# Two graph layers with layer norm: ScalarE squares node by node with row sums, and SyncE loads 12 of 16 blocks

### What does this kernel compute?

```python
def _L1_gnn_ref(x, edge_index, W, b):          # 100000 nodes, 64 features, 50000 edges
    row, col = (edge_index[0], edge_index[1])
    aggr = jax.ops.segment_sum(x[col], row, num_segments=x.shape[0])
    return jax.nn.relu(aggr @ W.T + b)
...
x = _layernorm(x + _L0_gnn_ref(x, ...), axis=-1)
x = _layernorm(x + _L1_gnn_ref(x, edge_index, L1_gnn_W, L1_gnn_b), axis=-1)

def _layernorm(x, axis=-1, eps=1e-05):
    m = jnp.mean(x, axis=axis, keepdims=True)
    v = jnp.var(x, axis=axis, keepdims=True)
    return (x - m) / jnp.sqrt(v + eps)
```

### What does the change do?

ScalarE squares the centred tile with 16 instructions, one per node of a partition, each of which also gives the sum over the 64 features (`accum_out`) into `zvar`. They are issued in three groups of 6, 4 and 6, one round later than the single square was, with the two relus between the groups. VectorE's reduction of the squares and its semaphore are gone. VectorE's add of x1 is put ahead of the scaling of the tile before, and the centring waits for all three groups of squares. SyncE loads 12 of 16 windows and ScalarE 4, all of them in one place behind the root.

```diff
-SP_WINDOWS = 9
+SP_WINDOWS = 12
+SQUARES = 3
...
-            def l1_square(t):
+            def l1_square(t, first, last):
                 act.wait_ge(zc_ready, t + 1)
-                act.activation(zsq, zc, ACT.Square).then_inc(zsq_ready, 1)
+                if t >= 1 and first == 0:
+                    act.wait_ge(zstd_ready, t)
+                for c in range(first, last):
+                    ins = act.activation(zsq[:, c, :], zc[:, c, :], ACT.Square, accum_out=zvar[:, c:c + 1])
+                ins.then_inc(zsq_ready, 1)
 
             def l1_deviation(t):
-                act.wait_ge(zvar_ready, t + 1)
+                act.wait_ge(zsq_ready, SQUARES * (t + 1))
...
-            windows_open(2)
-            windows(2, 0, 2)
             for t in range(STEPS):
+                if t >= 1:
+                    l1_square(t - 1, 0, 6)
+                l1_relu(t, 0)
+                if t >= 1:
+                    l1_square(t - 1, 6, 10)
+                l1_relu(t, 1)
+                if t >= 1:
+                    l1_square(t - 1, 10, TROWS)
+                    l1_deviation(t - 1)
                 if t + 2 < STEPS:
-                    windows(t + 2, 2, 4)
-                l1_relu(t, 0)
-                if t + 2 < STEPS:
-                    windows(t + 2, 4, 5)
-                l1_relu(t, 1)
-                if t + 2 < STEPS:
-                    windows(t + 2, 5, ACT_WINDOWS)
+                    windows_open(t + 2)
+                    windows(t + 2, 0, ACT_WINDOWS)
                 if t >= 1:
-                    l1_deviation(t - 1)
                     l1_store(t - 1)
-                l1_square(t)
-                if t + 3 < STEPS:
-                    windows_open(t + 3)
-                    windows(t + 3, 0, 2)
+            l1_square(STEPS - 1, 0, 6)
+            l1_square(STEPS - 1, 6, 10)
+            l1_square(STEPS - 1, 10, TROWS)
             l1_deviation(STEPS - 1)
...
-            def l1_centre(t):
+            def l1_add(t):
                 dve.wait_ge(x1_back[t % 2], 16 * (t // 2 + 1))
                 dve.tensor_tensor(z, gr_p, x1_in[t % 2], ALU.add).then_inc(z_ready, 1)
+
+            def l1_centre(t):
                 dve.wait_ge(z_ready, t + 1)
                 dve.wait_ge(gmean_ready, t + 1)
                 if t >= 1:
                     dve.wait_ge(z_done, t)
+                    dve.wait_ge(zsq_ready, SQUARES * t)
                 dve.tensor_tensor(zc, z, rows_b(gmean), ALU.subtract).then_inc(zc_ready, 1)
-
-            def l1_variance(t):
-                dve.wait_ge(zsq_ready, t + 1)
-                dve.tensor_reduce(zvar[:], zsq, AX_X, ALU.add).then_inc(zvar_ready, 1)
...
-                if t >= 1:
-                    l1_variance(t - 1)
                 if t < STEPS:
                     l1_mean(t)
+                    l1_add(t)
                 if t >= 1:
                     l1_scale(t - 1)
```

More of the change, by code:

```diff
@@ L406, in gnn_kernel @@
         z_ready, zc_ready, zsq_ready = sem("z_ready"), sem("zc_ready"), sem("zsq_ready")
-        zvar_ready, zstd_ready, zrstd_ready, z_done = sem("zvar_ready"), sem("zstd_ready"), sem("zrstd_ready"), sem("z_done")
+        zstd_ready, zrstd_ready, z_done = sem("zstd_ready"), sem("zrstd_ready"), sem("z_done")
         out_done = [sem(f"out_done{n}") for n in range(2)]
```

### What does the profiler show before the change?

One profiled execution on the slowest core, in us unless ns is written; L12 is line 12 of the kernel. 1 busy time (PEld: TensorE's weight loads), 2 busy tenths in 40 slices (PEclk: granted clock), 3 DMA queues, 4 the chain that ended last, 5 costly groups with the idle time before them and its releaser, 6 DMA issues.

```text
span 1873.5 us, 21524 instructions
## 1 busy us (share of the span) xinstructions
PE 1067.3 (57%) x4231; PEld 857.8 (46%) x4231; DVE 1367.0 (73%) x2251; ACT 670.3 (36%) x1433; POOL 1209.0 (65%) x1300
## 2 busy tenths in 40 slices
PE   0112567676676657666676666532457666666663
PEld 0001245454455445444554445421456666665663
DVE  9478657676776676677667666451799999889987
ACT  0000135554555455555545555420122222222222
POOL 0002677777777777777777777417777777777730
PEclk9999996566556665666666666555555555555555
DMA  5573455454445445544544454433767777777763
GB/s 111 165 276 138 154 182 166 135 160 148 132 148 156 140 134 155 157 131 140 160 145 134 146 162 126 147 104 73 161 181 189 190 197 197 188 191 196 195 166 94
DMA packets 226122, 293.74 MB, mean 157 GB/s; under 512 B 146681, under 2 KB 152278, under 8 KB 225771
## 3 DMA queue, kind: packets, MB, share of 16 engines
q1 hardware_dynamic: 119135, 175.25, 30.2%
q0 software_dynamic: 42336, 51.61, 14.0%
q10 hardware_dynamic: 64500, 65.36, 10.6%
HBM read 157.73 MB, written 137.01 MB: 157 GB/s over the span
## 4 chain that ended last, share of the span: by engine, by line
DVE 28%; POOL 19%; issue 18%; ACTq 10%; DMA 8%; PE 8%; ACT 5%; another core or an unknown queue 3%; SPq 1%; DVEq 1%; POOLq 0%
POOL ring L655 11%; POOL delta_table L659 8%; DMA ring<-edge_pairs,pair_idx 7%; ACTq L905 6%; PE p_rows L1039 4%; DVE pair_tile L1558 3%; DVE pair_tile L1553 3%; ACTq L434 3%; DVE feats L1324 3%; PE wide L1032 2%; DVE c_tile L1572 2%; DVE z_out L1572 2%; DVE K L1177 1%; DVE xsum L1342 1%
## 5 line engine op out<-in xcount | busy, mean ns | idle before, releaser
L655 POOL DMA_INDIRECT ring<-edge_pairs,pair_idx x392 | 379.1, 967 | 177.0 <-issue 117.4
L655 POOL DMA_INDIRECT ring<-xw_table,dst_idx x392 | 374.7, 956 | 172.9 <-issue 115.8
L659 POOL DMA_INDIRECT delta_table<-ring,row_idx x392 | 392.9, 1002 | 132.5 <-issue 106.7
L1032 PE MATMUL wide<-feats,w 96*128 96x512 f32 x196 | 194.6, 1095 | 273.6 <-DVE feats L1329 273.6
L786 ACT ACTIVATE wide<-pair_tile,xneg 128x64 f32<-128x64 f32 x720 | 178.3, 299 | 219.0 <-DVE xneg L1344 213.2
L1097 PE MATMUL wide<-pair_tile 128*128 128x64 f32 x800 | 177.2, 423 | 126.5 <-DVE pair_tile L1532 126.5
L1097 PEld LDWEIGHTS wide<-pair_tile 128*128 128x128 f32 x800 | 172.5, 332 | 132.2 <-DVE pair_tile L1532 132.2
L1097 PE MATMUL feat_banks<-pair_tile 128*128 128x64 f32 x768 | 170.1, 423 | 105.1 <-DVE pair_tile L1532 98.6
L1039 PEld LDWEIGHTS p_rows<-w,hidden_ring 128*128 128x128 f32 x784 | 193.0, 331 | 50.6 <-issue 50.6
L1097 PEld LDWEIGHTS feat_banks<-pair_tile 128*128 128x128 f32 x768 | 165.6, 332 | 109.6 <-DVE pair_tile L1532 103.0
L1032 PEld LDWEIGHTS wide<-feats,w 96*128 96x128 f32 x196 | 46.3, 294 | 361.0 <-DVE feats L1329 361.0
(11 more groups left out here) (249 smaller groups left out, 1680.5 us busy)
## 6 DMA issues: line engine op xcount, KB each, us to landing
delta_table<-c_tile SPq DMA_DIRECT2D x49, 512.0 KB, 2.7
pair_tile<-delta_table SPq DMA_DIRECT2D x49, 512.0 KB, 6.1
x_table<-pair_tile ACTq DMA_DIRECT2D x49, 512.0 KB, 3.8
pair_tile<-x_table SPq DMA_DIRECT2D x49, 512.0 KB
pair_tile<-in_x SPq DMA_DIRECT2D x48, 512.0 KB, 4.8
xw_table<-pair_tile SPq DMA_DIRECT2D x47, 512.0 KB, 2.8
pair_tile<-edge_rows SPq DMA_DIRECT2D x441, 32.5 KB
edge_rows<-ring POOLq DMA_DIRECT2D x49, 260.0 KB, 3.1
```

Source lines behind the costliest of these rows:

```text
L655: pool.indirect_dma_start(out=target, out_offset=None, in_=table, in_offset=bass.IndirectOffsetOnAxis(ap=at, axis=0)).then_inc(ready, 16)
L659: pool.indirect_dma_start(out=table, in_=source, in_offset=None, out_offset=bass.IndirectOffsetOnAxis(ap=at, axis=0), bounds_check=top, oo ...
L1032: pe.matmul(hid_p, w1[:], feats[n][:], start=True, stop=True).then_inc(hid_psum, 1)
```

### What were the times without the change?

| what | value |
|---|---|
| median of 3 runs | 1874.42 us (1874.35 to 1875.33) |
| profiled execution, its own time | 1875.46 us |
| its span | 1873.5 us |
| busy over the span: VectorE, GpSimd, TensorE, ScalarE | 1367.0, 1209.0, 1067.3, 670.3 us |
| VectorE busy from 1512.15 to 1831.86 us | 287.84 of 319.71 us |
| ScalarE busy in the same stretch | 74.43 us |
| relu of half a tile on ScalarE, 128x512 | 601 ns each |
| root on ScalarE, 128x16 | 308 ns each |
| GpSimd's 49 stores of sorted rows | first issued at 1277.9 us, last at 1795.8 us |

### Faster or slower?

The kernel now needs 3.6% more time.

The changed kernel took 1942.63 us in the median of 4 runs (1941.13 to 1944.04), the kernel before 1874.38 us: a ratio of 1.0361, 95% interval 1.0348 to 1.0374, so 68 us slower. The profiled execution's span is 1939.1 us.

The account below looks back on a forecast made before the run. ScalarE's loop, lengthened by 16 squares to about 12.3 us, was to set the second layer's round: 1.15 us more over 46 tiles, 53 us, plus 6 at the end, 1874 + 59, about 1933 us, range 1874 to 1985.

Parts of the forecast that it names:

- The 16 squares cost 0.42 us each, 6.7 us per tile.: On ScalarE, second layer: 16 squares of 64 elements with row sums, estimated 0.42 us each, 6.7 us in all.
- that loop of 12.3 us: ScalarE's loop: squares 6.7, relus 1.2, deviation 0.4, opening 0.4, four loads 3.0, store 0.6; 1.15 us more than before.
- SyncE's 12 loads take 8.4 us and its cycle is 11.1 us, the old round.: On SyncE: nine loads took 6.24 us, twelve need about 8.4, so its own cycle is about 11.1 us.
- the forecast's sum: The pieces of ScalarE's loop, squares, relus, deviation, opening, four loads and store with its wait, about 12.3 us.
- Little of VectorE's 1.21 us was on the path.: VectorE loses its 1.21 us sum of squares, which runs while ScalarE is loading, so little was on the path.
- The square chain adds 6 us at the end.: At the kernel's end, where no loads are left, the square chain adds another 6 us.
- The way to end not slower: Row sum free beyond 0.25 us, ScalarE's loop 9.6, SyncE's 11.1 sets the period: 1874 us; faster 0.08, within 0.2% 0.10.
- GpSimd's stores, 10.9 us apart: GpSimd's stores, 10.9 us apart, are a second floor for the first 35 tiles of the second layer.

### Why was the prediction right in its number and wrong in its steps?

The kernel became 68 us slower (1874.4 to 1942.6), and 59 had been forecast, with 1933 us. The number agrees by luck; the mechanism that carried it does not. The main cause of the loss is the handling of the window loads, and not, as forecast, that costly squares fill ScalarE. A round of the second layer took 12.55 us where it had taken 11.26, and two limits of nearly that length stand side by side: SyncE's list of twelve loads, and a closed path through ScalarE's four loads, which now stand behind the root. These four are issued, they land, VectorE opens its next round (with the instruction that needs all 16 windows of a tile), and the root of that round is what lets the next four go. With the 16 squares and row sums kept and only the loads put back (nine on SyncE, seven on ScalarE, in their old places) the kernel took 1900.5 us, 42 of the 68 us less. The other 26 us are what the squares cost over the kernel before with that handling of the loads, together with VectorE's new order. With the squares cut from 16 to three and the loads left as changed it took 1936.3 us, 6 us less.

- **"The 16 squares cost 0.42 us each, 6.7 us per tile."** Wrong in size. Reading the row sum is an instruction of its own of 186 ns, but it overlaps: from square to square are 0.24 us, 3.9 us for a tile. The Trainium skill, page "ScalarE: Activation LUTs", section "What ACT_TABLE_LOAD costs", gives 186 ns + 0.833 ns per element for an ACTIVATE without pointer operands, which is 239 ns for 64 elements; the trace agrees with 240. The same section of the Trainium skill lets back-to-back ones overlap by about 93 ns; an estimate from it is 0.15 us from start to start without the sum, and so about 0.09 for reading a sum. No run here had squares of this size without the sum.
- **"They all stand between centring and root, and that loop of 12.3 us sets the round."** Wrong. With the real 0.24 us the same sum is 9.5 us. VectorE's reciprocal waited for the root only once in the second layer, 4.3 us at its very end; before that VectorE was busy with its own round until the root was there. With the loads changed, the squares mattered in one way that was not seen: the last six and the root stand ahead of ScalarE's four loads and so push them back. That the path through these loads is 12.3 us long too (5.90 from opening to root, 1.08 to the first load, 5.32 from there to the next opening, medians between 1350 and 1860 us) is a coincidence; its largest parts, the landing of the loads and VectorE's and TensorE's work, are not in the forecast's sum.
- **"SyncE's 12 loads take 8.4 us and its cycle is 11.1 us, the old round."** Mis-sized, and this was the step that hid the cause. Between 1350 and 1860 us twelve loads took 9.5 us in the median, and from the start of the x1 load to the next list 2.7 us passed, where 2.57 had been read off: 12.3 in all, short waits included, and 12.6 in the mean from list to list. The old list had 98 us of waits to spare between 1340 and 1860 us, the new one 25. With nothing changed but the split, 12 on SyncE and 4 on ScalarE in early places, the kernel took 1908.8 us: 35 us lost, and in the second layer's rounds every wait for windows then ended with a load of SyncE's.
- **What was missing: where ScalarE's loads stand.** They moved from the start of its round to behind the root, and the last of them ends 2.6 us (median) before VectorE opens its round; VectorE stands idle at that time and is released by their landing in 45 of 49 rounds. It waited 104.5 us for windows between 1340 and 1860 us where it had waited 0.9. With the four loads put at the start of ScalarE's round that wait was 0.5 us, but relus and squares then stood behind them, VectorE waited 133 us for the relus, and the kernel took 1946.4 us; so no run shows what twelve loads on SyncE and the 16 squares would cost without a late place for something. The Trainium skill, page "Perfetto Trace Analysis", section "DMA Instruction — HWDGE (DVE, Sync)", says that such a record ends when the sequencer that issued the load is free for its next instruction, and leaves the data's movement out; the trace agrees: records of 0.34 us, and a wait of 2 us behind the last of them.
- **"Little of VectorE's 1.21 us was on the path."** Not contradicted. VectorE's busy time fell from 457.9 to 359.1 us between 1350 and 1850 us, in part because fewer rounds passed there, and nothing was gained. No run took this sum out alone.
- **"The square chain adds 6 us at the end."** From the last opening of a round to the end it was 2.0 us more (32.1 to 34.1).
- **The way to end not slower** took a plain activation's 0.25 us for a square and its sum, near the 0.24 that was measured, and expected 1874 us. So by its own condition the prediction should have ended there; that the number came out near all the same is owed to a loss that was not in its sum.

How the two limits act together is shown by easing each. With SyncE's register loads taken out (its rows then fixed ones) the kernel took 1928.7 us, with three squares instead of 16 1936.3 us, with both 1879.0 us. The 48 rounds of the second layer gained 5.9, 1.4 and 51.3 us; the rest lies ahead of them or at the end. Each alone left the other limit of about 12.5 us standing.

Open stays why SyncE's list is longer than its pieces: when ScalarE had three squares, SyncE waited only 10 us in 520 and its round was still 12.5 us, with single register loads of up to 1.74 us against a median of 0.27. Which traffic delays them was not tried. Whether GpSimd's stores, 10.9 us apart, would be the next floor no run shows; the shortest mean rounds were 11.26 us, in the kernel before, and 11.48 with fixed rows and three squares.

### What carries over to other kernels?

An engine that only issues loads still has a list, and it is costed whole: register loads, issues and the way from one tile's last instruction to the next tile's first; its waits in the kernel before tell how much of that can be added before it becomes the limit. Loads put directly ahead of their use cost their landing, however cheap their issue is, and all that is placed ahead of them on their engine is then on the path. Where taking out either of two suspects gains next to nothing, take out both in one run before letting either go.

### What did the runs show of the hardware that was not expected?

- A row sum from ScalarE does not add the length of its record: an ACTIVATE of 128x64 with the sum goes out every 0.24 us, though each has a record of 240 ns and a reading instruction of 186 ns behind it. What the sum adds to a square of this size was not measured.
- SyncE's register loads and issues vary. In the kernel after, between 1340 and 1860 us, register loads took 0.26 us at least, 0.27 in the median and up to 1.42 (1.74 with three squares); issues 0.33 us in the median and up to 1.58.
- A load from a fixed row was no faster to issue: 0.43 us in the median against 0.33 from a register's row. What fixed rows saved were the register loads and what goes with them, 9.5 to 6.2 us for twelve.
